# Cross-attention and local-attention layers on 8 cores: token shift wholly in PSUM, the queries' norm bound on Pool, a prologue by row tiles, and a new order of steps

**Profile.** The page is one execution under the profiler, slowest core; times in us unless marked ns, Lnnn a source line. Parts: engine busy times, 40 slices in busy tenths (PEclk is TensorE's granted clock), DMA queues, the critical chain, the costliest instruction groups (busy, mean ns, idle before and its releaser), DMA issues.

```text
span 127.7 us, 2628 instructions; the slowest of 8 cores (125.0 to 127.7 us)
## 1 busy us (share of the span) xinstructions
PE 120.0 (94%) x966; PEld 102.8 (80%) x966; DVE 81.6 (64%) x203; ACT 66.8 (52%) x151; POOL 31.1 (24%) x61
## 2 busy tenths in 40 slices
PE   6979999999999999999997898999999889999990
PEld 6959999999999999999864475878873557778880
DVE  0400037498999989746179998655647998673542
ACT  3022563634775369335052869956258674955420
POOL 0350000000002007710058952110105677010100
PEclk9999988888988888999999999999999999999999
DMA  3799988799894219620000000000000000000000
GB/s 77 119 247 284 337 244 251 179 311 237 282 302 66 57 31 361 151 37 6 3 0 0 3 0 0 5 0 0 5 0 0 3 0 5 0 0 0 5 0 26
DMA packets 16660, 11.60 MB, mean 91 GB/s; under 512 B 5176, under 2 KB 15240, under 8 KB 16648
## 3 DMA queue, kind: packets, MB, share of 16 engines
q1 hardware_dynamic: 16216, 11.37, 32.9%
q10 hardware_dynamic: 432, 0.07, 0.3%
HBM read 11.35 MB, written 0.08 MB: 89 GB/s over the span
## 4 chain that ended last, share of the span: by engine, by line
PE 73%; DVE 10%; ACT 5%; DMA 5%; issue 4%; SPq 1%; DVEq 0%; ACTq 0%
PE psum L615 20%; PE psum L649 20%; DMA w<-in_L_xattn_Wq_dram 5%; PE psum L843 4%; PE psum L584 4%; PE psum L814 3%; PE psum L757 2%; PE psum L802 2%; PE psum L783 2%; PE psum L856 2%; ACT prob L988 2%; DVE far L1283 1%; PE psum L747 1%; PE psum L696 1%; DVE far L1249 1%
## 5 line engine op out<-in xcount | busy, mean ns | idle before, releaser
L615 PE MATMUL psum<-q_sb,near 128*128 128x128 f32 x204 | 26.0, 293 | 0.0
L615 PEld LDWEIGHTS psum<-q_sb,near 128*128 128x128 f32 x204 | 25.6, 209 | 0.0
L584 PE MATMUL psum<-idle 128*128 128x128 f32 x96 | 17.2, 322 | 1.0 <-DVE idle L1142 1.0
L584 PEld LDWEIGHTS psum<-idle 128*128 128x128 f32 x96 | 15.4, 232 | 3.1 <-issue 1.8
L649 PE MATMUL psum<-far,near 128*128 128x129 f32 x102 | 14.1, 308 | 0.0
L649 PEld LDWEIGHTS psum<-far,near 128*128 128x128 f32 x102 | 13.9, 223 | 0.0
L649 PE MATMUL psum<-far 128*128 128x129 f32 x102 | 12.0, 276 | 0.0
L649 PEld LDWEIGHTS psum<-far 128*128 128x128 f32 x102 | 11.8, 194 | 0.0
L910 ACT COPY near<-psum 128x1024 f32<-128x1024 f32 x6 | 6.1, 1012 | 7.3 <-PE psum L615 7.3
L1118 POOL TENSOR_TENSOR far<-far,minus_half 128x4 f32<-128x4 f32 x8 | 8.5, 1068 | 4.8 <-DVE far L1252 2.4
L917 ACT ACTIVATE near<-near 128x1024 f32<-128x1024 f32 (+1 forms) x7 | 6.9, 983 | 5.2 <-DVE near L1198 5.2
(11 more groups left out here) (193 smaller groups left out, 213.3 us busy)
## 6 DMA issues: line engine op xcount, KB each, us to landing
far<-in_ctx_dram SPq DMA_DIRECT2D x5, 640.0 KB, 10.4
near<-in_ctx_keys_dram SPq DMA_DIRECT2D x5, 512.0 KB, 11.7
wqkv_sb<-in_L_ffn_wqkv_dram SPq DMA_DIRECT2D x1, 1536.0 KB, 10.9
w_sb<-in_L_ffn_w_dram SPq DMA_DIRECT2D x1, 682.0 KB
near<-in_ctx_keys_dram SPq DMA_DIRECT2D x2, 256.0 KB, 7.8
wo_sb<-in_L_ffn_wo_dram SPq DMA_DIRECT2D x1, 512.0 KB, 7.5
...
```

The lines of the kernel that those rows point to most:

```text
L584: pe.matmul(into[:, 0:P], idle[:, :], idle[:, :], start=True, stop=True)
L615: m = pe.matmul(psum[:, 2 * (i % 2) + s // 4, s % 4 * P:(s % 4 + 1) * P], keyT[:, tile * P:(tile + 1) * P], q_sb[:, j * P:(j + 1) * P], st ...
```

**Starting point.**

- time, median of 3 runs: 129.43 us (128.43 to 131.15)
- time of the profiled execution: 129.52 us
- span of the slowest core (core 4): 127.7 us
- spans of the 8 cores: 125.0 to 127.7 us
- PE busy / DVE / ACT / POOL: 94% / 64% / 52% / 31%
- chain that ended last, by engine: PE 73%, DVE 10%, ACT 5%, DMA 5%, issue 4%
- chain, by line: L615 20%, L649 20%, DMA of Wq 5%, L843 4%, L584 4%

**Computes.**

```python
def _layernorm(x, axis=-1, eps=1e-05):
    m = jnp.mean(x, axis=axis, keepdims=True)
    v = jnp.var(x, axis=axis, keepdims=True)
    return (x - m) / jnp.sqrt(v + eps)

# cross attention (k = v = context, q = layernorm(x))
scores = jnp.einsum('bqd,bkd->bqk', qp, kp) * scale
probs = jax.nn.softmax(scores, axis=-1)
ctx = jnp.einsum('bqk,bkd->bqd', probs, vp)
return jnp.einsum('bqd,ed->bqe', ctx, Wo) + bo

def shift_token(t):
    t1, t2 = jnp.split(t, 2, axis=-1)
    t2 = jnp.pad(t2, ((0, 0), (1, 0), (0, 0)))[:, :-1]
    return jnp.concatenate([t1, t2], axis=-1)

def l2norm(t):
    return t / jnp.clip(jnp.linalg.norm(t, axis=-1, keepdims=True), 1e-12)

def _layer(x, wqkv, qs, ksc, wo, lg, lb, w1, b1, w2, b2):
    h = shift_token(x)
    q, k, v = jnp.split(h @ wqkv, 3, axis=-1)          # then to heads
    q, k = rotary_xpos(l2norm(q) * qs, l2norm(k) * ksc)
    x = x + local_attention(q, k, v) @ wo
    h = shift_token(x)
    h = layernorm(h) * lg + lb
    a, g = jnp.split(h @ w1 + b1, 2, axis=-1)
    return x + (a * jax.nn.gelu(g, approximate=False)) @ w2 + b2

x = x + xattn(context, context, layernorm(x), ...)
x = x + two_layers(layernorm(x), ...)
```

**Patch.** Prologue: the load of Wq moves from SyncE's queue to ScalarE's, first in it; the load of bv moves from ScalarE's to SyncE's, behind the keys. Statistics, power, normalising, transpose, copy, query matmul and bias are done for each of the two row tiles by itself, and the scores of tile 0 wait for the queries of tile 0 alone. Shift: one more matmul with the identity writes the left half of the columns beside the shifted right half in the same PSUM bank, so that one statistics and one normalising instruction of 128 columns stand in place of two of 64. Norm bound: DVE's `max(sum, 1e-24)` ahead of the power becomes Pool's `min(power, 1e12)` behind it, for the queries. All numbers of `AT` are new, so the order of steps within the engines changes in places, and so are the counts and places of the matmuls on the zero tile: 48 before, 33 after (19 and 14 of them in the prologue).

```diff
--- before.py
+++ after.py
 AT = dict(
...
-    c_score=((8.90, 12.46, 14.24, 16.02, 17.80, 19.58, 21.50,), (10.68, 22.76, 24.54, 26.46, 28.99, 30.77, 32.55,),),
...
+    c_score=((8.30, 11.86, 13.64, 15.42, 17.20, 18.98, 21.14,), (10.08, 22.16, 23.94, 25.86, 27.94, 29.72, 33.30,),),
...
-    proj_k=((59.19, 62.47,), (88.07, 92.43,),),
-    proj_q=((57.24, 63.34,), (89.68, 91.56,),),
...
+    proj_k=((56.53, 62.91,), (86.91, 90.10,),),
+    proj_q=((58.69, 62.04,), (88.52, 90.97,),),
...
-BUSY_AT = {("c_score", 1, 1): 2, ("c_out", 1, 0): 2, ("turn_y", 0, 1): 2, ("proj_k", 0, 1): 2, ("turn_q2", 0, 0): 2,
-    ("scores0", 0, 1): 2, ("feed", 0, 0): 2, ("turn_f", 0, 1): 1, ("gate", 0, 1): 1, ("scores2", 1, 0): 3,
-    ("turn_q0", 1, 1): 1, ("turn_p0", 1, 1): 1, ("turn_z0", 1, 1): 1, ("shift", 1, 1): 2, ("turn_f", 1, 1): 3,
-    ("gate", 1, 1): 2}
-BUSY_FIRST = [13, 0, 2, 4]
+BUSY_AT = {("c_score", 1, 1): 1, ("turn_y", 0, 1): 6, ("proj_q", 0, 1): 1, ("scores0", 0, 1): 2,
+    ("turn_k1", 0, 1): 1, ("feed", 0, 0): 1, ("turn_y", 1, 0): 1, ("proj_k", 1, 1): 1, ("turn_p0", 1, 1): 1,
+    ("shift", 1, 1): 1, ("turn_f", 1, 1): 1, ("gate", 1, 1): 2}
+BUSY_FIRST = [8, 2, 2, 2]
...
@@ -403,7 +402,7 @@
         oT = [carve(t, INNER // P, P) for t in range(NT)]
         zT = [carve(t, INNER // P, P) for t in range(NT)]
         hn = [carve(t, D) for t in range(NT)]
-        fstats = [carve(t, 2, 6) for t in range(NT)]
+        fstats = [carve(t, 6) for t in range(NT)]
         fmv = [carve(t, 2) for t in range(NT)]
         frs = [carve(t, 1) for t in range(NT)]
         last = [carve(t, D) for t in range(NT)]
@@ -469,12 +468,12 @@
         def _(sp):
             sp.dma_start(x_sb[:, :, :], x_tok).then_inc(ld_x, 16)
             sp.dma_start(w4[:, 1, :], Wk).then_inc(ld_w, 16)
-            sp.dma_start(w4[:, 0, :], Wq).then_inc(ld_w, 16)
             for i, load in enumerate(key_loads):
                 c0, c1 = load[0] * P, min((load[-1] + 1) * P, NKEYS)
                 sp.dma_start(keyT[:, c0:c1], ctx_keys[:, c0:c1]).then_inc(ld_k[i], 16)
                 if c1 == NKEYS:
                     sp.dma_start(keyT[:, NKEYS:NK], ctx_keys[:, TAIL:P]).then_inc(ld_k[i], 16)
+            sp.dma_start(bvc[:, :], bv.rearrange("(p a) -> p a", a=1)).then_inc(ld_bv, 16)
             sp.dma_start(w4[:, 3, :], Wo).then_inc(ld_wvo, 16)
             sp.dma_start(w4[:, 2, :], Wv).then_inc(ld_wvo, 16)
             sp.dma_start(bob[:, :], bo.rearrange("(a d) -> a d", a=1).broadcast_to([P, D])).then_inc(ld_b, 16)
@@ -592,20 +591,22 @@
             pe.matmul(psum[:, 0, 0:1], w4[:, 1, :], bqc[:, :], start=True, stop=True).then_inc(pre_pe, 1)
             keep_busy(BUSY_FIRST[1], psum[:, 5, :])
             pe.wait_ge(ld_m, 16)
-            pe.wait_ge(xn_ready, 1)
             for t in range(NT):
-                m = pe.transpose(psum[:, 6, t * P:(t + 1) * P], y_sb[0][:, t, :], ident)
-            m.then_inc(x_turned, 1)
+                pe.wait_ge(xn_ready, t + 1)
+                pe.transpose(psum[:, 6 - 3 * t, 0:P], y_sb[0][:, t, :], ident).then_inc(x_turned, 1)
             keep_busy(BUSY_FIRST[2], psum[:, 5, :])
             pe.wait_ge(pre_act, 1)
-            pe.wait_ge(x_moved, 1)
-            pe.matmul(psum[:, 7, 0:NT * P], wqk, qT[:, :], start=True, stop=True).then_inc(q_made, 1)
+            for t in range(NT):
+                pe.wait_ge(x_moved, t + 1)
+                pe.matmul(psum[:, 7 - 5 * t, 0:P], wqk, qT[:, t * P:(t + 1) * P], start=True, stop=True).then_inc(q_made, 1)
             keep_busy(BUSY_FIRST[3], psum[:, 5, :])
             pe.wait_ge(q_ready, 1)
 
 
             def c_score(j, c):
                 i = chunk_no(j, c)
+                if j and c == 0:
+                    pe.wait_ge(q_ready, 2)
                 if i >= 2:
                     pe.wait_ge(kept, i - 1)
                 for s, tile in enumerate(chunks[c]):
@@ -822,11 +823,13 @@
                 if t:
                     pe.wait_ge(y1_ready, nth("add_o", l, 0))
                 r = q_rows(l, t)
-                m = pe.matmul(bank(t, 0)[r, 0:HD], (down if t else down_first)[r, r], y1[l][r, t, HD:D],
-                              start=True, stop=not t)
+
+                pe.matmul(bank(t, 0)[r, 0:HD], ident[r, r], y1[l][r, t, 0:HD], start=True, stop=True, skip_group_check=True)
+                m = pe.matmul(bank(t, 0)[r, HD:D], (down if t else down_first)[r, r], y1[l][r, t, HD:D],
+                              start=True, stop=not t, skip_group_check=True)
                 if t:
-                    m = pe.matmul(bank(t, 0)[:, 0:HD], edge[q_rows(l, 0), :], y1[l][q_rows(l, 0), t - 1, HD:D],
-                                  start=False, stop=True)
+                    m = pe.matmul(bank(t, 0)[:, HD:D], edge[q_rows(l, 0), :], y1[l][q_rows(l, 0), t - 1, HD:D],
+                                  start=False, stop=True, skip_group_check=True)
                 m.then_inc(shift_pe, 1)
 
             def turn_f(l, t):
@@ -881,19 +884,21 @@
 
         @block.scalar
         def _(act):
+            act.dma_start(w4[:, 0, :], Wq).then_inc(ld_w, 16)
+            act.dma_start(ident, mats[:, 0, :]).then_inc(ld_m, 16)
             act.dma_start(bqc[:, :], bq.rearrange("(p a) -> p a", a=1)).then_inc(ld_bq, 16)
-            act.dma_start(ident, mats[:, 0, :]).then_inc(ld_m, 16)
-            act.dma_start(bvc[:, :], bv.rearrange("(p a) -> p a", a=1)).then_inc(ld_bv, 16)
 
             act.wait_ge(pre_pe, 1)
             act.copy(wqk, psum[:, 4, 0:D]).then_inc(pre_act, 1)
-            act.wait_ge(x_turned, 1)
-            act.copy(qT[:, :], psum[:, 6, 0:NT * P]).then_inc(x_moved, 1)
             act.wait_ge(pre_pe, 2)
             act.copy(bqk, psum[:, 0, 0:1]).then_inc(pre_act, 1)
+            for t in range(NT):
+                act.wait_ge(x_turned, t + 1)
+                act.copy(qT[:, t * P:(t + 1) * P], psum[:, 6 - 3 * t, 0:P]).then_inc(x_moved, 1)
             act.wait_ge(pre_act, 2)
-            act.wait_ge(q_made, 1)
-            act.activation(q_sb[:, :], psum[:, 7, 0:NT * P], ACT.Identity, bias=bqk).then_inc(q_ready, 1)
+            for t in range(NT):
+                act.wait_ge(q_made, t + 1)
+                act.activation(q_sb[:, t * P:(t + 1) * P], psum[:, 7 - 5 * t, 0:P], ACT.Identity, bias=bqk).then_inc(q_ready, 1)
 
             def w_copy(a, b):
                 act.wait_ge(wo_turned, 1)
@@ -1057,8 +1062,9 @@
                 pool.tensor_tensor(rstd[:, ts, 0], rstd[:, ts, 0], minus_half[:, ts], ALU.pow).then_inc(rstd_ready, 1)
 
             link(pool.memset(minus_half[:, :], -0.5))
-            powers(0, slice(0, NT))
-            pool.wait_ge(rstd_ready, 1)
+            for t in range(NT):
+                powers(t, slice(t, t + 1))
+            pool.wait_ge(rstd_ready, NT)
             pool.memset(vals[:, KT, 0:D + 1], 0.0).then_inc(vals_set, 1)
             pool.memset(vals[:, 0:KT, D:D + 1], 1.0).then_inc(vals_set, 1)
             pool.wait_ge(vals_set, 2)
@@ -1097,7 +1103,7 @@
                     scale_table(l, k)
 
             def c_pow(j, b):
-                powers(1 + j, slice(j, j + 1))
+                powers(NT + j, slice(j, j + 1))
 
             def sin_k(g):
                 def step(l, t):
@@ -1115,7 +1121,12 @@
                     def step(l, t):
                         pool.wait_ge(summed, nth_of(f"sum_{name}", g, l, t))
                         hs = columns(l, t, g, k)
-                        pool.tensor_tensor(rinv[t][:, k, hs], ss[t][:, k, hs], minus_half[:, hs], ALU.pow).then_inc(made, 1)
+                        m = pool.tensor_tensor(rinv[t][:, k, hs], ss[t][:, k, hs], minus_half[:, hs], ALU.pow)
+                        if k == 0:
+
+                            link(m)
+                            m = pool.tensor_scalar(rinv[t][:, k, hs], rinv[t][:, k, hs], 1e12, None, ALU.min)
+                        m.then_inc(made, 1)
                     return step
                 return of
 
@@ -1155,11 +1166,11 @@
                                          ALU.subtract, ALU.mult)
 
             dve.wait_ge(ld_x, 16)
-            norm_stats(slice(0, NT))
-            dve.wait_ge(rstd_ready, 1)
             for t in range(NT):
-                m = normalise(t)
-            m.then_inc(xn_ready, 1)
+                norm_stats(slice(t, t + 1))
+            for t in range(NT):
+                dve.wait_ge(rstd_ready, t + 1)
+                normalise(t).then_inc(xn_ready, 1)
 
             def bv_rows(a, b):
                 dve.wait_ge(ld_bv, 16)
@@ -1214,7 +1225,7 @@
                 norm_stats(slice(j, j + 1))
 
             def c_norm(j, b):
-                dve.wait_ge(rstd_ready, j + 2)
+                dve.wait_ge(rstd_ready, NT + j + 1)
                 normalise(j).then_inc(y0_ready, 1)
 
             hh = HD // 2
@@ -1246,11 +1257,7 @@
                     def step(l, t):
                         dve.wait_ge(squared, nth("square_q", l, t) if name == "q" else nth_of("square_k", g, l, t))
                         hs = columns(l, t, g, k)
```

(165 more changed lines are left out.)

**Forecast.** The PE, without a gap from first scores to the end of the weighted sums, moves with its start; DVE carries the attention's front part in the layers. Sum: 129.4 - 0.8 (start) - 0.5 (clamp) - 0.7 (zero-tile matmuls) = 127.4 us, range 125.3 to 129.6.

**Outcome.** Change in run time: +4.8%.

The changed kernel takes 135.43 us (134.62 to 137.04) against 130.29 us for the kernel before (128.43 to 134.86): a ratio of 1.048, 95% interval 1.035 to 1.062. It is slower. (The ratio is of the runs within 1.5% of the fastest of each kernel, 135.26, 135.60 and 134.62 us against 128.43 and 129.43 us, as the others fell in a slower state of some of the cores; the two medians are over all four runs of each.) The profiled execution took 135.26 us, with a span of 133.3 us on its slowest core, core 5.

A forecast was written before the change was run, and what follows sets the result against it.

The forecast's parts named there:

- the start hangs on Wq: Prologue: the scores' start at 10.66 us hung on Wq, awaited until 7.66 us, with three hand-overs following.
- the first keys decide: Start of scores: once queries are ready, the first key loads set it, at about 9.9 us; 0.8 us gained.
- the queries could be ready near 8 us: Prologue: with Wq first on another queue and x handled by tile, tile 0's queries are ready near 8 us.
- The keys: Prologue loads: the two half-chunks land near 10 to 10.7 us, perhaps half a microsecond sooner with one issue less ahead.
- the forecast of 9.9: Start of the scores: forecast at about 9.9 us, 0.8 us gained of the 2.5 that the queries gain.
- The zero-tile matmuls: Layers: those at 109.86 and 111.39 us, 0.84 us on the chain, go away; 0.7 us gained.
- The rival that was named, the clock: From 64 us on: clock falls to 0.81 to 0.9, costing 3 to 5 us; slower by over 2% had chance 0.07.
- The order of steps: Changed order of steps: left at zero, with half a microsecond either way.
- The shift and the clamp: Layers: the shift's extra matmul, 0.15 to 0.2 us per last-tile unit, is paid back; the clamp's move gains 0.5 us.

**Why the prediction was wrong.**

The forecast was 127.4 us, 1.5% faster; the measured time was 135.43 us against 130.29 us, a ratio of 1.048.

**Main cause: the load of bq.** The change puts Wq first in ScalarE's DMA queue and thereby moves the 0.5 KB load of bq from first to third place. On the eight cores it then landed 5.1 to 7.8 us after its issue, instead of 2.2 to 3.2 us. In the PE's program bq's matmul stands ahead of the transposes of x. It ran at 6.8 to 9.5 us instead of 6.0 to 8.0 us, after 1.2 to 4.5 us of waiting, although Wq's product was done by 5.7 us on every core and x normalised by 6.1 us on the slowest; its transposes began only at 10.9 us there. After the wait the PE ran at half clock on most cores, so that bq's matmul to the first score took up to 4.4 us instead of 2.5. The first score came 2.8 us later in the mean and 3.4 us later on the slowest core (13.90 against 10.49 us), and the scores and weighted sums behind it took no less than before (52.5 against 52.3 us in the mean), so nothing was made up. Three runs show it. With the PE's early wait for bq taken away from the changed kernel, and bq left out of the query bias for it, the time was 1.008 (1.004 to 1.012) of the kernel before's on the same chip. The changed kernel with only a cosine and a sine product moved, which keeps the late bq, had 1.042 on that chip. And the kernel before, given only the new load order, had a median span 3.5 us longer on cores with a mean clock above 0.9 and 4.7 us longer on cores at about 0.83.

**The step that failed: that the start hangs on Wq and that then the first keys decide, 0.8 us gained.** The prediction followed the chain through the one load that ended last before, and asked of the change only whether that load and the keys would come sooner. Wq did: its matmul ran at 4.6 instead of 7.7 us. That the queries could be ready near 8 us held too, once nothing waited for bq: the two cores that then did not wait for keys began their scores at 7.8 and 7.9 us. What was left out is that putting one load first puts another last. The diff shows it, and the trace of the kernel before had a good part of the price: on its slowest core the third loads took 5.9 us (Wq, SyncE's queue) and 6.0 us (bv, ScalarE's), the first of 0.5 KB 3.0 us. Issued at 1.67 us, a third load of 6.0 us lands at 7.7 us; the mean of bq's matmul was 8.07 us. On the other cores bv had taken 3.3 to 5.0 us, so on most cores the third place of ScalarE's queue was dearer in the changed kernel; whether for Wq in front of it or for the keys that were issued 0.46 us earlier beside it is open.

**The keys: the size was near, the direction wrong.** I let them land half a microsecond sooner, as they are issued sooner (I took the second of them to be issued at 2.9 us; it was 2.67). They are issued sooner, at 1.74 instead of 2.19 us, but the first of them landed at 8.4 instead of 7.7 us in the mean of the cores, and at 10.8 instead of 9.6 us on the slowest. There the keys alone would have held the scores beyond the 10.49 us of the kernel before. Without the wait for bq the first scores came at 9.3 to 10.3 us on the six cores that waited for keys, near the forecast of 9.9, and at 9.28 us in the mean of all, against 9.40 us in the kernel before on its own chip: with bq out of the way the new load order gained next to nothing.

**The zero-tile matmuls: the gain was larger than forecast, and its price was left out of the sum.** I counted 0.7 us for those that go, 33 instead of 48. With all of the old ones put back into the changed kernel with the old loads, the layers took 58.86 instead of 57.6 us, so removing them was worth 1.25 us there. But behind the thinner stream the PE fell to half clock before the last gate and up projections on some cores (2.90 us instead of 1.57), and the last stretch took 8.3 us in the mean instead of 7.2. With the old ones back it took 7.2 to 7.3 us on cores at full clock. In the mean of that profile about as much was given back as was gained. With the old loads, the median span of cores above 0.9 was 125.2 us with the fewer ones and with all of them; only on cores at about 0.83 were the fewer ones better, 136.1 against 138.8 us.

**The rival that was named, the clock, came true in part, and otherwise than told.** I had it fall to 0.81 over the whole second half. In the profiled execution of the changed kernel it stayed at full speed from 75 to 115 us on every core; it fell to half, in the prologue behind the wait and at the very end. As a cause by itself it is refuted: the changed kernel with all old zero-tile matmuls still had a median span 4.9 us longer than the kernel before's (cores above 0.9). It makes the wait dearer, and it can cost without a late bq: with the old loads and the few zero-tile matmuls, four of eight cores still ran the prologue at half speed, from bq's matmul to the first score in 4.27 instead of 2.4 us.

**The order of steps, left at zero with half a microsecond either way.** From the last weighted sum to the last transpose the change takes 57.64 us against 57.20, on every core. Since the zero-tile matmuls that went gave 1.25 us there, order, shift and norm bound together cost about 1.7 us; they were not taken apart. Some 0.8 us of it lie right behind the weighted sums: the transpose of row tile 1 comes 5.06 us after them instead of 4.28. I took a cosine product that DVE now does ahead of the merge of row tile 1 for the reason; with it moved behind the merge, the transpose came after 5.2 us. That theory fell, and which of the new places costs it is open.

**The shift and the clamp.** In the last unit, from the start of the addition that feeds the shift to the end of the normalising, the kernel before took 3.09 us and the changed one 3.26 us. "Zero" was close. The 0.5 us I counted for moving the clamp from DVE to Pool can't be seen in a stretch that grew; it wasn't isolated, so no run shows this gain.
